# Moving the high halves of split weights from Pool to ScalarE in a fused attention and mixture-of-experts layer

### Which function is being tuned?

```python
xn = layernorm(x)                                  # x: 8 x 512 x 256, float32
q, k, v = xn @ Wq.T, xn @ Wk.T, xn @ Wv.T          # 16 heads of 16
k = k / norm(k)
rho = (1 - sigmoid(Wl * mean(k) + bl)) * sigmoid(Wg * mean(k) + bg)
S_t = rho_t * S_(t-1) + (1 - rho_t) * v_t k_t^T    # scan over time, per head
y_t = q_t S_t;  attn = y @ Wo.T
ffn = shared(xn) + sum over the top 2 of 8 experts of gate_e * expert_e(xn)
#     shared and expert: gelu(xn @ w1.T + b1) @ w2.T + b2, 256 -> 1024 -> 256
out = x + attn + ffn
```

### What was edited?

ScalarE makes the high halves of pieces 24 to 71, right after it made the high halves of the activations of a unit and ahead of its loads for the next attention tile; Pool waits for them, subtracts and stores. Pieces 0 to 23 stay as they were, and so do the numbers of pieces beside each unit.

```diff
+EARLY_SPLITS = 3 * PIECES
...
+        def pieces_of(i):
+            def before(s):
+                return min(EARLY_SPLITS + 3 * min(s, 5) + max(0, min(s - 5, 8)) + 2 * max(0, s - 13), PIECES * (NE + 1))
+
+            return range(before(i), before(i + 1))
...
                 to = hl[n % 2][:, :] if own else wf[:, n, :]
-                pool.wait_ge(raw_in[n % 2], 16 * (n // 2 + 1))
-                if own:
-                    wait(pool, w_stored[m % 2], 16 * (m // 2))
-                pool.tensor_copy(to[:, 0:PW], raw[n % 2][:, :]).then_inc(w_cast, 1)
+                if n < EARLY_SPLITS:
+                    pool.wait_ge(raw_in[n % 2], 16 * (n // 2 + 1))
+                    if own:
+                        wait(pool, w_stored[m % 2], 16 * (m // 2))
+                    pool.tensor_copy(to[:, 0:PW], raw[n % 2][:, :]).then_inc(w_cast, 1)
                 pool.wait_ge(w_cast, n + 1)
...
+            def cast_piece(n):
+                m = n - PIECES
+                if n == EARLY_SPLITS:
+                    act.wait_ge(w_cast, n)
+                act.wait_ge(raw_in[n % 2], 16 * (n // 2 + 1))
+                act.wait_ge(w_stored[m % 2], 16 * (m // 2))
+                act.activation(hl[n % 2][:, 0:PW], raw[n % 2][:, :], ACT.Copy).then_inc(w_cast, 1)
...
                 gelu_high(i)
                 if i + 2 < NS:
                     load_unit(i + 2)
+                for n in pieces_of(i):
+                    cast_piece(n)
                 if tile_of(i + 1) is not None:
                     load_tile(tile_of(i + 1))
```

More of the change, by code:

```diff
@@ L415, in _ @@
             load_raw(0)
-            for n in range(3 * PIECES):
+            for n in range(EARLY_SPLITS):
                 split(n)
@@ L419, in _ @@
             pool.wait_ge(kp_cleared, 2)
-            tile, piece = 0, 3 * PIECES
+            tile = 0
             for i in range(NU + 1):
@@ L437, in _ @@
                     tile = min(tile + 4, NT)
-                more = 3 if i < 5 else 1 if i < 13 else 2
-                for n in range(piece, min(piece + more, PIECES * (NE + 1))):
+                for n in pieces_of(i):
                     split(n)
-                piece = min(piece + more, PIECES * (NE + 1))
                 if i == NS + 1:
```

### What did one profiled run look like?

One profiled execution on the slowest core, in us unless ns is written; L12 is line 12 of the kernel. 1 busy time (PEld: TensorE's weight loads), 2 busy tenths in 40 slices (PEclk: granted clock), 3 DMA queues, 4 the chain that ended last, 5 costly groups with the idle time before them and its releaser, 6 DMA issues. The chain is left out here.

```text
span 1006.7 us, 20795 instructions
## 1 busy us (share of the span) xinstructions
PE 891.1 (89%) x8228; PEld 851.1 (85%) x8228; DVE 664.0 (66%) x922; ACT 444.3 (44%) x878; POOL 627.2 (62%) x603
## 2 busy tenths in 40 slices
PE   2888769909799988899989899999999999999995
PEld 2778769809688888899889889999999999999995
DVE  6555368828569778889988888888786333433331
ACT  4657555323234243353434434445443445444441
POOL 4366577328687788778888887446464445645433
PEclk9999979959798998999999999999999999999998
DMA  9999976855945658977898868556666473555320
GB/s 316 188 343 358 373 257 215 235 186 152 272 113 139 213 115 196 340 267 249 277 314 278 287 216 262 198 172 190 244 194 183 84 203 63 79 150 133 59 31 1
DMA packets 98511, 204.94 MB, mean 204 GB/s; under 512 B 23840, under 2 KB 62256, under 8 KB 94320
## 3 DMA queue, kind: packets, MB, share of 16 engines
q0 software_dynamic: 35776, 75.42, 28.9%
q1 hardware_dynamic: 47920, 68.67, 22.5%
q10 hardware_dynamic: 14720, 59.52, 16.2%
HBM read 132.37 MB, written 77.22 MB: 208 GB/s over the span
## 5 line engine op out<-in xcount | busy, mean ns | idle before, releaser
L626 PE MATMUL ps_low<-xT_hi,wf 128*128 128x256 f32 x880 | 254.6, 289 | 10.5 <-DMA b1f<-b 6.3
L730 PE MATMUL ps_o<-wf,g_hi 128*128 128x256 f32 x880 | 256.8, 292 | 0.8 <-DVE yb L1044 0.8
L565 ACT ACTIVATE g_sb<-ps_low,b1f 128x256 f32<-128x256 f32 x440 | 181.5, 473 | 170.5 <-PE ps_low L628 169.8
L731 PE MATMUL ps_o<-wf,g_hi 128*128 128x256 f32 x880 | 251.2, 286 | 0.0
L732 PE MATMUL ps_o<-wf,g_lo 128*128 128x256 f32 x880 | 250.7, 285 | 0.0
L627 PE MATMUL ps_low<-xT_lo,wf 128*128 128x256 f32 x880 | 249.9, 284 | 0.0
L410 POOL DMA_INDIRECT out<-yb,meta_all x78 | 138.2, 1772 | 179.3 <-DVE yb L1047 113.2
L628 PE MATMUL ps_low<-xT_hi,wf 128*128 128x256 f32 x880 | 249.8, 284 | 0.0
L626 PEld LDWEIGHTS ps_low<-xT_hi,wf 128*128 128x128 f32 x880 | 170.2, 193 | 14.5 <-DMA b1f<-b 7.6
L730 PEld LDWEIGHTS ps_o<-wf,g_hi 128*128 128x128 f32 x880 | 169.9, 193 | 5.7 <-DVE yb L1044 1.0
L627 PEld LDWEIGHTS ps_low<-xT_lo,wf 128*128 128x128 f32 x880 | 170.3, 193 | 0.0
(11 more groups left out here) (171 smaller groups left out, 1406.8 us busy)
## 6 DMA issues: line engine op xcount, KB each, us to landing
wsp<-hl POOLq DMA_DIRECT2D x64, 512.0 KB, 5.7
mem<-decay_d ACTq DMA_DIRECT2D x32, 1024.0 KB, 6.3
wf<-wsp SPq DMA_DIRECT2D x64, 512.0 KB, 6.3
rec<-rec_d ACTq DMA_DIRECT2D x32, 640.0 KB, 8.6
raw<-w_all POOLq DMA_DIRECT2D x72, 256.0 KB, 6.5
rec_d<-mem SPq DMA_DIRECT2D x8, 2048.0 KB, 8.7
res<-x SPq DMA_DIRECT2D x8, 512.0 KB, 10.2
xs<-g_sb SPq DMA_DIRECT2D x8, 512.0 KB, 7.8
```

The lines of the kernel that those rows point to most:

```text
L565: act.activation(g_sb[:, j, :], low[:, j // 2, (j % 2) * U:(j % 2 + 1) * U], ACT.Gelu_apprx_tanh, bias=b1f[:, j:j + 1]).then_inc(gelu_done, 1)
L626: pe.matmul(dst, lh, rh, start=(k == 0), stop=False)
L730: pe.matmul(dst, g_hi[p][:, j, own], wh, start=(j == 0 and m == 0), stop=False)
L731: pe.matmul(dst, g_hi[p][:, j, own], wl, start=False, stop=False)
```

### How long did it take before?

| | before |
|---|---|
| time, median of 3 | 1018.4 us |
| the profiled execution: its time, its span | 1008.63 us, 1006.7 us |
| TensorE busy | 891.1 us (89%) |
| VectorE busy | 664.0 us (66%) |
| Pool busy | 627.2 us (62%) |
| ScalarE busy | 444.3 us (44%) |
| Pool cast of a piece, own buffers (x64) | 758 ns mean |
| Pool subtraction of a piece (x64) | 1456 ns mean |
| load of `raw`, issue to landing | 6.5 us median |
| mean granted TensorE clock | 0.951 |

### What was expected?

TensorE was taken to set the pace (89% busy), with a stall around 200 us waiting for the first record. Before 1018.4 + 11 for the later start + 2 for units 5 to 25 = about 1031 us, range 1020 to 1043.

### Faster or slower?

New time over old: 1.0488, so slower.

The kernel after takes 1068.4 us (median of 4 runs, 1061.7 to 1072.9), the kernel before 1018.1 us (median of 4): the ratio is 1.0488, with a 95% interval of 1.0429 to 1.0547. It is 50 us slower; forecast was 1031 us, at most 1043.

What follows compares the result with a forecast made beforehand.

Steps and rivals of the forecast that it cites:

- The direction and the head: Chance of slower 0.83; casts ahead of the sigmoid and decay products' copy start unit 5 9 to 14 us later.
- The third cast of unit 0: In units 0 to 4 it waits for a buffer Pool frees, then a load; the sigmoid moves 7 to 11 us later.
- the casts of unit 1: Delay the copy of the decay products by 2 to 3 us beyond the 7.0 us of idle time ahead of it.
- the slower units 2 to 4: Their slowing by ScalarE's casts was to hide in TensorE's stall around 200 us.
- The middle: Units 5 to 25: raw data lands before ScalarE comes, record load issued 0.6 to 1.2 us later; costs 1 to 3 us.
- The rival that was named: Held-back pieces free DMA engines while products are stored and spread (161 to 215 us); about 1012 us, chance of faster 0.09.
- The lighter Pool: Part of the faster case: Pool with fewer casts shortens the middle; ends at about 1012 us, chance of faster 0.09.
- the length of the casts: Units 5 to 25: casts ahead of the record load delay its issue by 0.6 to 1.2 us.

### Why was the prediction wrong?

**The direction and the head: right in direction and size, with one of its two limits overlooked.** The forecast was that ScalarE's casts, which stand in units 0 to 4 ahead of the steps of the decay products, would start the first attention tile 9 to 14 us later. With ScalarE casting in units 0 to 4 alone the kernel took 1030.3 us, 12.6 us more than the 1017.7 us of the kernel before on that chip (11 us by the ratio of 1.0106, interval 4 to 18). The third cast of unit 0 did wait for a piece that Pool could only load after it had subtracted an earlier one (6.2 us after the change), and the sigmoid moved from 13.2 to 21.2 us behind unit 0's `xT_hi` copy (ScalarE's copy of the turned rows, one for each unit), the copy of the products from 29.0 to 37.1: 8 us each, so that the casts of unit 1 added next to nothing where 2 to 3 us had been counted. With the record load moved ahead of the casts, ScalarE stood still until the products were there, and that load went out 9.6 us later than before. So this mechanism is real. But the forecast also said that the slower units 2 to 4 hide in TensorE's long stall. They don't: after the change, and with the casts in units 0 to 4 alone, the first record load went out 0.5 us behind the start of unit 4's last cast, which in the changed kernel was 4.9 us later than the products alone would have it. With the casts moved behind the sigmoid and the copy, the sigmoid was back at 13.6 us and the time was not (1027.6 us, 1.0145 of before).

**The middle: the step that failed.** The forecast held that in units 5 to 25 the raw data lands before ScalarE comes for it, that the record load goes out only 0.6 to 1.2 us later, and that this costs 1 to 3 us. With ScalarE casting in units 5 to 25 alone, the kernel took 1053.4 us: 35.7 us more. The raw data does not land first. Before, ScalarE waited for no raw piece in these units, and Pool requested each unit's second piece behind its `vp`, the values scaled by the scans' result, which waits for VectorE's scans of the current record. That was harmless, as Pool alone used the piece. The change puts ScalarE's load of the next record behind that piece. So the record is loaded after the piece, the piece is requested after the scans, and the scans follow the features (ScalarE's high halves of the queries and values) of the record before: a ring. It closes in the units from 13 on, which split two pieces each. In the nine of the units 13 to 24 in which Pool has a `vp`, the record load went out 11.1 to 18.3 us behind the features; in the three whose tile is the last of its sequence, Pool has no `vp`, the ring is open, and it was 4.9 us. Before, it was 5.4 to 9.0 us in all of them. The twelve units took 248.5 us together, 214.3 before: 34 of the 39 us that the profiled executions differ by between unit 6's and unit 26's copies.

**The main cause of the measured 50 us, with some 36 of them, is this ring: a wait for raw weights placed ahead of the record load on ScalarE.** Two runs show it from both sides. With nothing moved but the record load, to ahead of the casts, the kernel took 1017.3 us, 1.0004 of before (0.997 to 1.0037), and the units 13 to 24 took 214.6 us. With every cast given back to Pool and only the wait for the raw pieces left ahead of ScalarE's loads in units 5 to 25, it took 1054.6 us, 36.9 us more than before, and these units took 251.7 us. The casts themselves (48 of 0.65 us), and Pool's waits for them, cost nothing that can be seen in the time: with the load first, Pool still waited 22.3 us for them in the units 13 to 25. The head's casts by themselves cost the other 11 to 13 us.

The Trainium skill, "DMA: Bandwidth & Descriptors", section "Anatomy of one DMA — SWDGE (gpsimd) path", says that DMA engines don't wait on semaphores, and that such a wait happens on the issuing sequencer before dispatch. The trace agrees for ScalarE, and it shows that a wait which stands ahead of a load holds the load too: ScalarE waited 3.5 us for a raw piece, its cast began at 449.71 us, and the two loads behind it went out at 449.72 and 450.30 us.

**The clock.** From unit 13's `xT_hi` copy to unit 26's the mean granted clock fell from 0.95 to 0.89, and TensorE's busy time rose from 215 to 222 us, so a part of the loss may be slower matmuls. It is not a cause of its own: with the record load ahead of the casts the clock was back at 0.96 and the busy time at 209 us.

**The rival that was named,** less traffic while the products are stored and spread, did not come about: SyncE's spreading DMAs were issued over 39.9 us, 38.8 before. The lighter Pool, named with it, shortened the middle by 3 us against the profiled execution of before (364.8 us with the record load first, 368.0).

**What stays open.** With the record load first, the head is still 13 us longer in the profiled execution, and the median equals that of before, though the casts in units 0 to 4 alone cost 11 to 13 us. Either the middle gains from a lighter Pool, or the profiled execution of before, about 9 us under its median, flatters it. The middle was 364.8 us against 368.0 in that execution and 372 in the kernel with casts in the head alone; that is 3 to 7 of the 13 us, so the first accounts for a part at best, and no run separates the two.

### What carries over to other kernels?

An instruction put on an engine with spare time brings its waits with it, and everything behind it in that engine's order inherits them: list what stands behind, loads above all, and for each new wait follow back who must have run for it to end. If that path leads back to something the held load feeds, it is a ring, and its period can set the pace while no engine is full (here TensorE 85% busy, Pool 54%, ScalarE 44%). Put loads for the next step ahead of such a wait; here this one exchange of order is worth 51 us.

### What did the runs show of the hardware?

A wait holds ScalarE's later DMA issues, but execution ahead of them doesn't. Where both raw pieces had landed, the record load was issued at 464.05 us, while its place in the program is behind casts that started at 465.48 us. Where the cast had waited for its piece, until 449.71 us, the first load behind it went out 0.01 us after the cast's start and the record load at 450.30, before the cast ended. So in these rows the cast's own 0.6 us did not delay the loads; only its wait did. The forecast had charged the record load with the length of the casts and not with their waits, which is the wrong way round. The rows also show that an engine's starts are not strictly in the order of its program, as was said ahead of the forecast: a DMA that ScalarE issues can start before arithmetic that stands ahead of it, though not before a wait that does.
